# Down weights of the first expert layer: two buffers fetched tile by tile in place of eight resident experts

**Profile.** How to read it: one execution, slowest core, us unless ns; L and a number is a source line. 1 busy time by engine, 2 the same in 40 slices (tenths; PEclk the granted TensorE clock), 3 DMA queues, 4 the chain that set the end, 5 groups by cost and what they waited for, 6 DMA issues and landing times. The chain is left out here.

```text
span 2331.0 us, 33913 instructions
## 1 busy us (share of the span) xinstructions
PE 2014.5 (86%) x12680; PEld 1028.2 (44%) x12680; DVE 1333.2 (57%) x2072; ACT 1217.8 (52%) x1706; POOL 580.7 (25%) x287
## 2 busy tenths in 40 slices
PE   7799999999996399997579999999999760999980
PEld 5322322322322299995313333333333250999970
DVE  6588888888885311214588887878877151111116
ACT  3499889898894011112317766767767610333320
POOL 2466666566563300003410000000000005000005
PEclk9899999999998599998759999999999975999995
DMA  8420000000002556564500000000000053555533
GB/s 250 169 93 12 14 13 19 12 12 16 12 8 73 184 182 225 208 232 135 139 28 8 15 8 15 8 8 15 8 8 1 2 170 113 179 182 181 183 128 104
DMA packets 103700, 196.30 MB, mean 84 GB/s; under 512 B 15766, under 2 KB 74134, under 8 KB 97526
## 3 DMA queue, kind: packets, MB, share of 16 engines
q1 hardware_dynamic: 96262, 179.09, 23.3%
q0 software_dynamic: 4608, 12.59, 1.7%
q10 hardware_dynamic: 2672, 2.49, 0.3%
HBM read 155.47 MB, written 38.14 MB: 83 GB/s over the span
## 5 line engine op out<-in xcount | busy, mean ns | idle before, releaser
L991 DVE TENSOR_SCALAR arena<-psum 128x1024 f32<-128x1024 f32 x416 | 492.9, 1220 | 118.2 <-PE psum L955 118.2
L1286 ACT ACTIVATE arena<-psum 128x512 f32<-128x512 f32 x832 | 435.0, 603 | 232.5 <-PE psum L1194 232.0
L1221 DVE TENSOR_REDUCE arena<-psum 128x1 f32<-128x802 f32 (+1 forms) x512 | 481.7, 986 | 126.8 <-PE psum L1164 125.1
L854 POOL TENSOR_TENSOR arena<-arena 128x2048 f32<-128x2048 f32 x112 | 402.6, 3600 | 229.0 <-DVE arena L991 229.0
L907 PE MATMUL psum<-arena 128*32 128x512 f32 x3328 | 400.5, 598 | 2.7 <-ACT arena L1022 2.5
L1022 ACT ACTIVATE arena<-arena 128x2048 f32<-128x2048 f32 x208 | 383.7, 1896 | 1.0 <-POOL arena L854 1.0
L1398 PE MATMUL psum<-arena 128*128 128x128 f32 x2720 | 318.5, 278 | 3.5 <-DVE arena L1456 3.5
L1398 PEld LDWEIGHTS psum<-arena 128*128 128x128 f32 x2720 | 317.7, 195 | 7.6 <-issue 4.6
L1164 PE MATMUL psum<-arena 99*128 99x512 bf16 (+2 forms) x1024 | 275.1, 352 | 31.5 <-DVE arena L1221 16.2
L1194 PE MATMUL psum<-arena 102*128 102x512 bf16 x832 | 268.6, 387 | 5.0 <-ACT arena L1286 3.1
L955 PE MATMUL psum<-arena 96*128 96x512 bf16 x832 | 225.4, 385 | 11.1 <-DMA arena<-q_parts 9.9
(11 more groups left out here) (159 smaller groups left out, 1197.4 us busy)
## 6 DMA issues: line engine op xcount, KB each, us to landing
arena<-in_w SPq DMA_DIRECT2D x55, 1024.0 KB, 5.0
arena<-in_w SPq DMA_DIRECT2D x23, 2048.0 KB, 8.0
arena<-q_parts SPq DMA_DIRECT2D x192, 64.0 KB, 2.2
arena<-k_parts SPq DMA_DIRECT2D x24, 416.0 KB, 8.3
arena<-sorted_in SPq DMA_DIRECT2D x62, 128.0 KB, 2.0
sorted_out<-arena SPq DMA_DIRECT2D x62, 128.0 KB, 1.8
sorted_in<-xnT SPq DMA_DIRECT2D x14, 512.0 KB, 8.1
q_parts<-arena SPq DMA_DIRECT2D x24, 256.0 KB, 2.2
```

The lines of the kernel that those rows point to most:

```text
L854: pool.tensor_tensor(unit(ering, place(c, v, NE)), p, p, ALU.mult).then_inc(squared_pool, 1)
L991: dve.tensor_scalar(unit(pring, place(c, v, NN))[:, 2 * QC * (i % 2):2 * QC * (i % 2 + 1)], pair(i), 1.0, 1.0, ALU.add, ALU.max).then_inc( ...
L1221: dve.tensor_reduce(mx2[:, m // 2, m % 2:m % 2 + 1], slot[k][:, 0:hi - lo], AX.X, ALU.max).then_inc(mread, 1)
L1286: act.activation(ring[:, i % NW, :], b.bank[i % NS1][:, :], ACT.Exp).then_inc(exped, 1)
```

**Old kernel.**

| | us |
|---|---|
| median of 3 runs | 2331.17 |
| lowest, highest | 2326.60, 2332.53 |
| the profiled execution, its own time | 2332.93 |
| its span in the profile | 2331.0 |
| TensorE busy in the span | 2014.5 (86%) |
| VectorE busy | 1333.2 (57%) |
| ScalarE busy | 1217.8 (52%) |
| GpSimd busy | 580.7 (25%) |

**Reference program.**

```python
def _L0_ffn_ref(hidden_states, router_w, router_b, w1, w2):
    x = hidden_states.reshape(-1, d)                 # 2048 x 256
    logits = x @ router_w + router_b
    route = jax.nn.softmax(logits, axis=1)
    max_prob = jnp.max(route, axis=1, keepdims=True)
    max_ind = jnp.argmax(route, axis=1)
    for e in range(num_experts):                     # 8
        h = x @ w1[e]                                # 256 -> 2048
        a, g = jnp.split(h, 2, axis=1)
        y = jax.nn.silu(a) * g @ w2[e]               # 1024 -> 256
        out = jnp.where((max_ind == e)[:, None], y, out)
    out = out * max_prob
```

**Change tried.** In the first layer the core now holds the down weights of two experts in place of eight. `load_down` fetches the 1 MB of the tile's expert into buffer `t % 2`: for tiles 0 and 1 in `route`, behind each `load_up`, for the others in the loop of `experts`, behind `load_up` and a wait for the `fall` that read the buffer last. `fall` waits for the load of its buffer and takes the buffer by a constant index. The second layer keeps its eight resident experts and their loads in `route`.

```diff
 def expert_weights(b, l):
-    words = E * MC * D + 2 * DC * W + (E * MC + E * D) * l
+    held = E if l == 1 else 2
+    words = held * MC * D + 2 * DC * W + (E * MC + E * D) * l
     b.used = 41600 - words
-    b.w2all = b.carve([P, E, MC, D])
+    b.w2all = b.carve([P, held, MC, D])
...
-    b.w2_in, b.bias_in = b.sem(f"x{l}_w2_in"), b.sem(f"x{l}_bias_in")
+    b.w2_in, b.bias_in = [b.sem(f"x{l}_w2_in{k}") for k in range(2)], b.sem(f"x{l}_bias_in")
...
 def load_resident(sp, b, io, l):
     if l == 1:
...
-    for e in range(E):
-        sp.dma_start(b.w2all[:, e], io[f"w2_{l}"][e].rearrange("(c p) n -> p c n", p=P)).then_inc(b.w2_in, 16)
+        for e in range(E):
+            sp.dma_start(b.w2all[:, e], io[f"w2_{l}"][e].rearrange("(c p) n -> p c n", p=P)).then_inc(b.w2_in[0], 16)
...
                 sp.wait_ge(up, NH * (t - 1))
                 load_rows(t)
                 load_up(sp, b, io, l, t)
+                if l == 0:
+                    sp.wait_ge(down, t - 1)
+                    load_down(sp, b, io, l, t)
                 if t >= 3:
                     store(t - 3)
...
+            def down_weight(e, m):
+                return b.w2all[:, e, m, :] if l == 0 else b.w2all[:, bass.ds(e, 1), m, :].rearrange("p a n -> p (a n)")
+
             def fall(t):
                 k = t % 2
-                if t == 0:
-                    pe.wait_ge(b.w2_in, 16 * E)
-                e = expert_of(pe, b, t)
+                if l == 0:
+                    pe.wait_ge(b.w2_in[k], 16 * (t // 2 + 1))
+                elif t == 0:
+                    pe.wait_ge(b.w2_in[0], 16 * E)
+                e = k if l == 0 else expert_of(pe, b, t)
...
                     mm = pe.matmul(out[:, 0:D], h[k][:, m, :],
-                                   b.w2all[:, bass.ds(e, 1), m, :].rearrange("p a n -> p (a n)"), start=(m == 0),
+                                   down_weight(e, m), start=(m == 0),
                                    stop=(m == MC - 1))
...
+def load_down(sp, b, io, l, t):
+
+    e = expert_of(sp, b, t)
+    sp.dma_start(b.w2all[:, t % 2], io[f"w2_{l}"][bass.ds(e, 1)].rearrange("a (c p) n -> p (a c) n", p=P)
+                 ).then_inc(b.w2_in[t % 2], 16)
...
 def route(nc, b, io, l):
...
             for t in range(2):
                 load_up(sp, b, io, l, t)
+                if l == 0:
+                    load_down(sp, b, io, l, t)
```

**Estimate beforehand.** The prediction took TensorE to bound the kernel in the first expert stage. From 2331 us it added 20 us for late up weights and took off 3 us in routing: 2348 us, between 2331 and 2366.

**After the run.** The edit cost 1.2% of the run time.

The changed kernel takes 2356.03 us (median of 4 runs, 2352.75 to 2363.0) against 2330.96 us for the kernel before (median of 4, 2326.6 to 2332.53): a ratio of 1.0115, 95% interval [1.0088, 1.0141]. It is slower by some 25 us, or 1.1%: a small change, under 2%, but clear of the spread of the runs. The profiled spans are 2331.0 and 2354.6 us.

A forecast was written before the change was run, and what follows sets the result against it.

The forecast's parts named there:

- TensorE bounds the stage, and the bytes fit: First expert stage: TensorE busy 40.00 of 40 us; transfers of 3.3 MB take 10.0 of 10.82 us a tile.
- The up weights come 12.8 us after the end of a down product, 2 us late: Expert loop: 0.9 to issue, 1.9 to first data, 3.3 down weights, 6.0 up weights, 0.7 rows and store; 10.8 us available.
- the up weights are issued 3.6 us later than before: Expert loop: rows and up weights issue behind the queue's wait for the down product, 3.6 us later than before.
- A late load costs half of its lateness, as the loop spans two tiles: Expert loop: a load 2 us late costs 1 us a tile, over about 20 tiles +20 us.
- Routing gives 3 us back: Routing: VectorE's 10.3 us wait for small broadcasts competing with the eight loads shrinks, perhaps 3 us back.

**Why the prediction was right.**

The main cause, shown: the change puts a wait for a down product, and then a 1 MB load, ahead of the next tile's 2 MB of up weights in one queue that is worked off in order. Neither alone makes the kernel slower by more than 0.2%: with the same 23 loads fetched one turn later, so that wait and load come behind the up weights that were held back, it took 2331.16 us (ratio 1.0008, interval 0.9998 to 1.0018); with the wait alone and no loads in the loop 2332.08 us (1.0011, 1.0002 to 1.0021). Together they take 2356.03 us (1.0115).

- *TensorE bounds the stage, and the bytes fit.* The prediction put the sum of transfers at 10.0 of 10.82 us a tile. With the loads one turn later TensorE was busy for 40.00 of 40 us while the DMA engines ran at 89% and 316 GB/s; 0.89 x 10.82 is 9.6 us a tile. Right.
- *The up weights come 12.8 us after the end of a down product, 2 us late.* The prediction added up 0.9 us to the issue of the down weights, 5.9 us until these, the rows and the store have moved, and 6.0 us for the up weights behind them. In one tile of the changed kernel the parts measured 0.75, 5.6 and 6.84 us, 13.2 us in all; over the 20 tiles of the loop the whole is 12.0 to 13.7 us, 12.7 in the mean. Sum and parts were right. That the up weights move behind the whole 1 MB shows in the traffic of that tile: from the issue of the down weights to their landing 1.33 million bytes, while they make 1.31 with rows and store; from there to the landing of the up weights 2.10, which is the up weights. With only half of each load in the loop the kernel took 2343.68 us, so half the bytes give back half of the 25 us. One remark beside the sum was off: that the up weights are issued 3.6 us later than before. They were issued 2.6 us ahead of the end of the down product and are now issued 3.4 us behind it (862.51 to 865.90 us), 6.0 us later, because the queue also issues the down weights, a store and the rows first. With the wait alone and no load in the loop it was 1.7 us behind that end. The forecast did not suffer, as this time runs beside the transfer of the down weights.
- *A late load costs half of its lateness, as the loop spans two tiles.* The end of one tile's down product releases the up weights of the third tile after it, and between that end and the start of their up product TensorE has one whole tile of other work, 10.8 us. A load that lands 12.7 us after that end is 1.9 us late. Half of that over 20 tiles is 19 us, as the prediction had it (2 us late, 1 us a tile, 20 us in all). Measured are 11.93 against 10.81 us a tile, +23.55 us over 21 tiles. In this are 15 recorded waits of the up product for its weights, 16.7 us, and a wait of 1.0 us for sorted rows, which now go out behind the down weights and land in 5.3 us, not 2.0; the prediction had not asked when the rows are due. The recorded waits do not hold all of it: by the timeline an up product begins 0.92 us behind the end of the down product ahead of it, in the mean of the 20 tiles, where before the change it began 0.17 us ahead of that end. That makes 21.8 of the 23.55 us.
- *Routing gives 3 us back.* This step failed. The small broadcasts for which VectorE waits at the start of routing did land sooner, but its wait fell only from 10.30 to 8.58 us, and two of the new loads fall into the scatter of the sorted rows: that stretch grew from 22.23 to 25.76 us. With these two loads issued after it, it was 22.57 us. From the first transfer of routing to the first load of sorted rows the kernel took 77.10 us before and 78.61 after: 1.5 us more, not 3 us less. This, and the stage's 3.5 us above its forecast, are the 8 us between 2348 and 2356. The two misses add up and do not cancel, so the forecast owes its direction and size to the mechanism and not to luck.

That the kernel before does not lose by loading all eight experts in routing is the other half. From the first transfer of routing to the first load of up weights (54.87 us) VectorE, the busiest engine there, was busy for 26.97 us, and without the eight loads the DMA engines' share in that stretch is 0.01. The 8 MB lie there at a price of some 2 us (54.87 us with them, 52.85 without).

The Trainium skill, page "DMA: Bandwidth & Descriptors", section "Anatomy of one DMA — SWDGE (gpsimd) path", says that DMA engines do not wait on semaphores: a wait is done by the issuing sequencer, ahead of the dispatch. The section is about transfers issued from GpSimd, and those here are issued from SyncE; the trace agrees for these too: with the wait in the loop the store, rows and up weights behind it all go out only after the down product's end, the up weights 1.7 us after it without the load and 3.4 us with it, though their own buffer was free some 3.7 us before that end.

**What to carry to other kernels.**

In a queue that is worked off in order, put each load behind the event that frees its buffer, in the order in which those events happen and the data are due. A load with much slack must not stand, with its wait, ahead of one that has little: fetched one turn later, the same bytes through the same buffers took 2331.16 us in place of 2356.03, within 0.2% of the kernel that fetches none of them in the loop. Ask, too, what a load that has been moved out of the way now runs beside: two loads of 1 MB beside the scatter of the rows cost 3.2 us. To see whether a late load costs its lateness or a part of it, count how many steps the loop of wait, load and use spans.

**What the runs showed of the hardware.**

With 89% of the DMA engines' time taken (316 GB/s), loads that go out in order of need still landed in time: in the kernel that fetches the down weights one turn later, the up weights' landing was 7.9 us at the median, no worse than the 8.0 us before the change. What became slower was small transfers issued behind a large one: rows of 128 KB landed in 2.0 us before the change, and in 5.3 us after it, where they are issued about 1 us behind 1 MB of down weights.

A load moved behind the load that was issued before it on the same queue, although it was asked for long before that one had landed: 2 MB of up weights, issued 2.6 us behind 1 MB of down weights, moved in the 6.84 us after these had landed (2.10 MB, 307 GB/s).

A load whose address comes from a register takes SyncE's queue 1.1 to 1.5 us. Between the end of the issue of the rows and the issue of the up weights, where the program only reads the expert's number, the queue stood 0.74 us before the change (912.35 to 913.09 us) and 1.15 us after it (864.75 to 865.90); the issue itself took 0.4 us.

Loads beside GpSimd's scatter of rows to HBM slow it: with 2 MB more in that stretch it took 25.4 to 25.8 us in three kernels, and 22.2 to 22.6 us in the three without.
